# Causal attention in pairs of heads: first scores on two 64-row tiles, outputs in one bank copied by VectorE

## What was changed

The first scores of both heads of a pair are taken together. The stack of head 0 lies in rows 0 to 71 as before, that of head 1 begins at row 64, with its last eight rows at row 0 and its maxima at row 8. First scores use rows 0 to 63 for head 0 and rows 64 to 127 for head 1, so eight of the nine products of parts enter the maximum; the second scores still use all. Each head has a place of two banks, the outputs of both halves share one bank one after the other and VectorE copies them; units go by halves of the queries, not by key tiles; TensorE's list is new. The last pair's additions of head 1 by VectorE move into its last step.

```diff
+PAIR_PLACES = (((0, 0, 3, 0), (1, 0, 3, 24), (2, 0, 3, 48)),
+               ((0, 0, 3, 64), (1, 0, 3, 88), (2, 0, 2, 112), (2, 2, 3, 0)))
+PAIR_SHIFT = (72, 8)
...
-    SMALL, LARGE, S2, OB = 0, 1, 3, 6
+    S1, S2, OB = (0, 2), 4, 7
+    HALF = 64
...
-    units = [(kt, c) for kt in range(KTS) for c in range(CH) if kt * P < (c + 1) * GROUP]
+    units = [(kt, c) for c in range(CH) for kt in range(KTS) if kt * P < (c + 1) * GROUP]
...
-    turns = list(range(10)) + ["sums"] + list(range(10, 15)) + ["max"] + list(range(15, 2 * NU))
-    order = [3, 5, 1, 7, 2, 6, 0, 4]
+    turns = list(range(13)) + ["sums", "max"] + list(range(13, 2 * NU))
+    order = [3, 7, 0, 4, 6, 5, 2, 1]
...
-            def first_scores(i, m):
-                qt, bank = max_banks(m)
-                maxed.wait(pe, i.times(NQ, m - 2))
...
+            def first_scores(i, g):
+                qt = order[g]
+                maxed.wait(pe, i.times(NQ, 2 * g - 1))
+                last = qt * P // GROUP
+                for c in range(last + 1):
                     n = min(GROUP, (qt + 1) * P - c * GROUP)
...
+                    for h in (0, 1):
+                        rows = slice(h * HALF, (h + 1) * HALF)
+                        op = nc.tensor.matmul(ps[:, S1[h] + c, 0:n], qs[i.slot(4)][rows, h, qt * P:(qt + 1) * P],
+                                              ks[i.slot(4)][rows, h, c * GROUP:c * GROUP + n], start=True, stop=True)
+                        if c == last:
+                            op.then_inc(s1_mm.sem, 1)
...
+                second(0, 3)
                 first(0)
...
                 if three:
                     weigh(i - 3, COUPLES - 1)
...
+                second(3, 6)
+                first(1)
+                if two:
+                    weigh(j, 0)
+                second(6, 10)
                 first(2)
+                if two:
+                    weigh(j, 1)
+                second(10, 13)
                 first(3)
+                if three:
+                    sum_up(i - 3)
+                if there(n, 1):
+                    turn_shift(i - 1)
+                second(13, 16)
                 first(4)
                 if two:
+                    weigh(j, 2)
+                second(16, 19)
                 first(5)
                 if two:
                     weigh(j, 3)
+                second(19, 22)
+                first(6)
                 if two:
                     weigh(j, 4)
                 second(22, 24)
+                first(7)
...
-                nc.scalar.activation(o_out[:, c, :], ps[:, OB + c, :],
-                                     ACT.Copy).then_inc(o_read.sem, 1)
...
+            def read_output(h, c, o_read, first):
+                pv_mm.wait(dve, h.times(2 * NU, 2 * units.index(((c + 1) * GROUP // P - 1, c)) + 1))
+                if not first:
+                    dve.wait_ge(stored[c], h.times(16))
+                nc.vector.tensor_copy(o_out[:, c, :], ps[:, OB, :]).then_inc(o_read.sem, 1)
...
+                    if m == 2 and there(n, 3):
+                        read_output(i - 3, 1, o_read1, n == 3)
+                    if m == 6 and there(n, 2):
+                        read_output(i - 2, 0, o_read0, n == 2)
```

More of the change, by code:

```diff
@@ L1439, in load_stack_pair @@
     for n in (0, 1):
-        for r in range(PARTS):
-            rows = slice(r * PARTS * HD, (r + 1) * PARTS * HD)
+        for r, first, end, at in PAIR_PLACES[n]:
+            rows = slice(at, at + (end - first) * HD)
             q = S.q_parts[bass.ds(b, 1), r, bass.ds(h + n, 1), :, :].rearrange("b h d t -> (b h) d t")
-            sp.dma_start(q_stack[rows, n, :], q.broadcast_to([PARTS, HD, SEQ])).then_inc(loaded, 16)
-            k = S.k_parts[bass.ds(b, 1), :, bass.ds(h + n, 1), :, :].rearrange("b a h d t -> (b a) (h d) t")
+            sp.dma_start(q_stack[rows, n, :], q.broadcast_to([end - first, HD, SEQ])).then_inc(loaded, 16)
+            k = S.k_parts[bass.ds(b, 1), first:end, bass.ds(h + n, 1), :, :].rearrange("b a h d t -> (b a) (h d) t")
             sp.dma_start(k_stack[rows, n, :], k).then_inc(loaded, 16)
@@ L1454, in attend_pairs @@
     VD = LATENT
-    SMALL, LARGE, S2, OB = 0, 1, 3, 6
+    S1, S2, OB = (0, 2), 4, 7
+    HALF = 64
     RING2 = 3
-    units = [(kt, c) for kt in range(KTS) for c in range(CH) if kt * P < (c + 1) * GROUP]
+    units = [(kt, c) for c in range(CH) for kt in range(KTS) if kt * P < (c + 1) * GROUP]
     NU = len(units)
-    FIRST = CH
-    ADDS = NU - FIRST
+    added_units = [u for u, (kt, c) in enumerate(units) if kt > 0]
+    ADDS = len(added_units)
     COUPLES = NU // 2
     RING = 5
-    turns = list(range(10)) + ["sums"] + list(range(10, 15)) + ["max"] + list(range(15, 2 * NU))
-    order = [3, 5, 1, 7, 2, 6, 0, 4]
+    turns = list(range(13)) + ["sums", "max"] + list(range(13, 2 * NU))
+    order = [3, 7, 0, 4, 6, 5, 2, 1]
     NQ = 2 * KTS
-    LOADS = 16 * (4 * PARTS + 1)
+    LOADS = 16 * (2 * sum(len(p) for p in PAIR_PLACES) + 1)
     NP = HEADS // 2
@@ L1497, in weights @@
     def weights(j, u, h):
[L1499 to L1502, removed]
+        o, (kt, c) = offset(u), units[u]
+        if kt == 0:
+            return acc[:, j.slot(2), h, c, o:GROUP]
+        return prob[:, added_units.index(u) % RING, h, o:GROUP]
     BOTH = slice(0, 2)
@@ L1525, in add @@
         if kt == 1:
-            pv_mm.wait(eng, j.times(2 * NU, 2 * c + last))
+            pv_mm.wait(eng, j.times(2 * NU, 2 * units.index((0, c)) + last))
         else:
-            wait_for_added(eng, j, units.index((kt - 1, c)) - FIRST, last)
+            wait_for_added(eng, j, added_units.index(units.index((kt - 1, c))), last)
         sums = acc[:, j.slot(2), heads, c, offset(u):GROUP]
@@ L1549, in wait_for_bank @@
             at -= RING2
-    def max_banks(m):
-        qt = order[m % KTS]
-        return qt, (SMALL if qt * P < GROUP else LARGE)
     def run(eng, step):
@@ L1588, in tensor @@
                 s.open(pe)
-            def first_scores(i, m):
-                qt, bank = max_banks(m)
-                maxed.wait(pe, i.times(NQ, m - 2))
-                q, k = qs[i.slot(4)], ks[i.slot(4)]
-                h = m // KTS
-                for c in range(CH):
-                    n = min(GROUP, (qt + 1) * P - c * GROUP)
[L1597 to L1600, removed]
+            def first_scores(i, g):
[3 more added lines that the diff above has]
+                for c in range(last + 1):
+                    n = min(GROUP, (qt + 1) * P - c * GROUP)
+                    for h in (0, 1):
[4 more added lines that the diff above has]
+                            op.then_inc(s1_mm.sem, 1)
             def second_scores(j, t):
@@ L1620, in weigh @@
                     if kt == 0:
-                        (o_read0, o_read1)[c].wait(pe, j.times(1, -1))
+                        if c == 0:
+                            o_read1.wait(pe, j.times(1, -1))
+                        else:
+                            o_read0.wait(pe, j.times(1))
                     for h in (0, 1):
                         v = vs[j.slot(4)][:, h, kt * VD:(kt + 1) * VD]
-                        nc.tensor.matmul(ps[h * VD:(h + 1) * VD, OB + c, offset(u):GROUP], v, weights(j, u, h),
+                        nc.tensor.matmul(ps[h * VD:(h + 1) * VD, OB, offset(u):GROUP], v, weights(j, u, h),
                                          start=kt == 0, stop=kt == (c + 1) * GROUP // P - 1).then_inc(pv_mm.sem, 1)
@@ L1628, in sum_up @@
                 for h in (0, 1):
-                    wait_for_added(pe, j, NU - FIRST - 1, h)
+                    wait_for_added(pe, j, ADDS - 1, h)
                 wait_for_bank(pe, "sums", j.c + 1)
@@ L1661, in second @@
                             second_scores(j, u)
+                second(0, 3)
                 first(0)
-                second(0, 3)
-                first(1)
-                second(3, 4)
                 if three:
                     weigh(i - 3, COUPLES - 1)
-                second(4, 5)
+                second(3, 6)
[3 more added lines that the diff above has]
+                second(6, 10)
                 first(2)
-                second(5, 7)
+                if two:
+                    weigh(j, 1)
+                second(10, 13)
                 first(3)
-                second(7, 8)
+                if three:
[3 more added lines that the diff above has]
+                second(13, 16)
                 first(4)
                 if two:
-                    weigh(j, 0)
+                    weigh(j, 2)
+                second(16, 19)
                 first(5)
[L1678 to L1699, removed]
                 if two:
                     weigh(j, 3)
[L1702 to L1705, removed]
+                second(19, 22)
+                first(6)
                 if two:
                     weigh(j, 4)
-                first(15)
                 second(22, 24)
+                first(7)
             project.wait_for_banks(pe)
@@ L1714, in scalar @@
         def scalar(act):
```

(66 more changed lines are left out.)

## The program it belongs to

```python
q = (x @ Wq + bq).reshape(Bv, Tv, N_HEAD, HEAD_DIM)
k = (x @ Wk + bk).reshape(Bv, Tv, N_HEAD, LATENT)
v = (x @ Wv + bv).reshape(Bv, Tv, N_HEAD, LATENT)
qc = jnp.einsum('bthd,dl->bthl', q, Wc)
att = jnp.einsum('bthl,bshl->bhts', qc, k) * SCALE
causal = jnp.tril(jnp.ones((Tv, Tv), dtype=bool))
att = jnp.where(causal[None, None], att, -jnp.inf)
att = jax.nn.softmax(att, axis=-1)
y = jnp.einsum('bhts,bshl->bthl', att, v).reshape(Bv, Tv, N_HEAD * LATENT)
return y @ Wo + bo
```

## Where the time went without the edit

| what | value |
|---|---|
| median of 3 runs | 3000.92 us (2997.91 to 3005.27) |
| the profiled execution | 2998.27 us, span 2996.3 us |
| PE busy over the span | 2470.6 us (82%) |
| DVE busy | 2301.4 us (77%) |
| ACT busy | 1892.1 us (63%) |
| POOL busy | 1221.7 us (41%) |
| mean granted TensorE clock | 0.945 |

### One profiled run, no edit

One profiled execution on the slowest core, in us unless ns is written; L12 is line 12 of the kernel. 1 busy time (PEld: TensorE's weight loads), 2 busy tenths in 40 slices (PEclk: granted clock), 3 DMA queues, 4 the chain that ended last, 5 costly groups with the idle time before them and its releaser, 6 DMA issues. The chain is left out here.

```text
span 2996.3 us, 43398 instructions
## 1 busy us (share of the span) xinstructions
PE 2470.6 (82%) x13082; PEld 1084.4 (36%) x13254; DVE 2301.4 (77%) x4200; ACT 1892.1 (63%) x3760; POOL 1221.7 (41%) x1394
## 2 busy tenths in 40 slices
PE   6897799999999799969999999996845565665666
PEld 4544222222222354424444444375721111111266
DVE  7778788888888467866666666676459999999963
ACT  2213588888888511216666666604649999999764
POOL 2015433433334201528889888911732020200036
PEclk9999899999999999979999999996979999999879
DMA  4002322222232200552222222264221111111123
GB/s 102 1 1 80 95 75 75 75 75 75 75 107 90 81 1 1 194 175 77 86 87 88 88 89 90 80 210 141 79 79 43 43 42 43 42 43 32 36 72 91
DMA packets 193925, 229.11 MB, mean 76 GB/s; under 512 B 55824, under 2 KB 122128, under 8 KB 193248
## 3 DMA queue, kind: packets, MB, share of 16 engines
q1 hardware_dynamic: 158960, 193.15, 20.0%
q0 software_dynamic: 31360, 30.05, 4.0%
q10 hardware_dynamic: 3376, 3.15, 0.4%
HBM read 139.72 MB, written 87.95 MB: 76 GB/s over the span
## 5 line engine op out<-in xcount | busy, mean ns | idle before, releaser
L1350 DVE TENSOR_REDUCE neg_max<-ps 128x1 f32<-128x1024 f32 x512 | 601.9, 1219 | 98.7 <-PE ps L1243 91.0
L1323 ACT ACTIVATE prob<-ps 128x512 f32<-128x512 f32 x1024 | 556.3, 601 | 93.8 <-PE ps L1257 80.4
L2650 DVE TENSOR_REDUCE neg_max<-ps 128x1 f32<-128x1024 f32 x512 | 581.1, 1208 | 13.5 <-PE ps L2444 13.4
L2520 ACT ACTIVATE ps<-ps,neg_max 128x1024 f32<-128x1024 f32 x512 | 557.3, 1090 | 23.3 <-DVE neg_max L2650 22.5
L1530 POOL TENSOR_TENSOR acc<-acc,prob 128x512 f32<-128x512 f32 (+3 forms) x320 | 535.3, 1692 | 64.8 <-PE ps L1624 31.6
L1779 DVE CUSTOM_DVE_ANT_0 ps<-ps,mask_strip 128x512 f32<-128x512 f32 (+7 forms) x512 | 382.4, 776 | 222.0 <-PE ps L1598 222.0
L2444 PE MATMUL ps<-k_stack,q_stack 128*128 128x512 bf16 x1000 | 322.9, 408 | 245.8 <-ACT ps L2520 225.0
L1738 ACT ACTIVATE prob<-ps 128x512 f32<-128x512 f32 (+3 forms) x640 | 270.6, 474 | 210.1 <-PE ps L1612 149.7
L1257 PE MATMUL ps<-q_stack,k_stack 128*128 128x512 bf16 x946 | 293.2, 386 | 11.5 <-DMA k_low<-k_parts 4.7
L1267 PE MATMUL ps<-prob,v 128*32 128x512 f32 x2048 | 281.3, 621 | 3.6 <-ACT prob L1323 0.7
L2444 PEld LDWEIGHTS ps<-k_stack,q_stack 128*128 128x128 bf16 x1024 | 62.3, 99 | 501.7 <-ACT ps L2520 423.8
(11 more groups left out here) (368 smaller groups left out, 3911.0 us busy)
## 6 DMA issues: line engine op xcount, KB each, us to landing
q_stack<-q_parts SPq DMA_DIRECT2D x576, 48.0 KB
k_stack<-k_parts SPq DMA_DIRECT2D x576, 48.0 KB
o_quads<-o_out SPq DMA_DIRECT2D x64, 256.0 KB
v<-v_wide SPq DMA_DIRECT2D x32, 512.0 KB
o_pairs<-o_out SPq DMA_DIRECT2D x64, 256.0 KB
num<-o_pairs SPq DMA_DIRECT2D x8, 2048.0 KB, 8.3
q_parts<-parts SPq DMA_DIRECT2D x24, 384.0 KB, 2.8
k_parts<-parts SPq DMA_DIRECT2D x24, 384.0 KB, 2.9
```

Of the source, the lines that this page charges most:

```text
L1323: nc.scalar.activation(prob[:, m % RING, :], ps[:, bank(m), :], ACT.Exp).then_inc(exped.sem, 1)
L1350: nc.vector.tensor_reduce(neg_max[:, i.slot(2), m:m + 1], ps[:, first:first + 2, :].rearrange("p b n -> p (b n)"), AX.X, ALU.max, negate=T ...
L2520: nc.scalar.activation(s, s, ACT.Exp, bias=neg_max[:, n % 2, qt:qt + 1], accum_out=sums[:, cols(n * KTS + qt, 1)]).then_inc(summed.sem, 1)
L2650: nc.vector.tensor_reduce(neg_max[:, n % 2, qt:qt + 1], ps[:, first:first + 2, :], AX.XY, ALU.max, negate=True).then_inc(maxed.sem, 1)
```

## Timing with the edit

Run time stayed within half a per cent, up by 0.41%.

The kernel after the change takes 3013.52 us (median of 9 runs, 3007.21 to 3020.49), the kernel before 3001.38 us (median of 10). The ratio is 1.0041, with a 95% interval of 1.003 to 1.0052: slower by 12 us, where 34 us less had been forecast.

The account below looks back on a forecast made before the run. TensorE was taken to bound the causal stage at 19.2 us a pair; 2.1 off gives 17.1, meetings of three engines make it 18.1, so 1.1 less for about 31 pairs, 34 us: 2966 us, range 2942 to 2993.

Parts of the forecast that it names:

- TensorE bounds the stage before: Causal stage, kernel before: TensorE is the limit, busy 99.4 of 100 us; GpSimd 89.5, VectorE 65.2, ScalarE 61.5.
- Side by side takes 2.1 us a pair off TensorE, down to 17.1: First scores of a pair: about 4.1 us one after the other, 2.1 side by side; TensorE from 19.2 to about 17.1.
- the forecast step of -1.1 us a pair: Causal stage: a pair goes from 19.2 to 18.1 us, 1.1 us less for about 31 pairs, 34 us.
- The maxima become a chain: First scores wait for both heads' maxima before; VectorE idles eight times a pair, some 4.6 us on 12.5, 17.1 in all.
- the meetings of TensorE, VectorE and GpSimd add 1.0 us a pair: Causal stage: three engines at about 17.1 us, each in fixed order, meet now and then, so a pair takes 18.1 us.
- GpSimd's floor of 17.2 us: Causal stage: GpSimd's additions, untouched by the change, set a floor of 17.2 us a pair.
- The copies fit in VectorE's gaps: VectorE in the causal stage: the two copies fit in its idle gaps, some 4.6 us a pair.
- the ends were left as they were: Start and end of the causal stage: taken as unchanged in the forecast.
- The way to the other side: TensorE and VectorE out of step, 0.3 us more at eight meetings: 20.5 us a pair, about 3040 us; slower given 0.09.

## Looking back

### Why the prediction was wrong

**The main cause.** Putting the first scores of two heads side by side on 64 rows saves TensorE time, and the change pays it back in two ways. The first is that every passage of TensorE between a product on 64 rows and one on the whole array costs 0.095 us, and 9 such passages a pair are new. The second is the new order with its banks, in which TensorE waits some 1.1 us a pair where it had hardly waited before: 0.54 us behind ScalarE's copy of the sums, 0.36 us for VectorE's maxima and 0.21 us for an exponential (read in the kernel of the table's second row). Three timed steps lead from before to after:

| kernel | time | a pair | step |
|---|---|---|---|
| before | 3001.4 us | 19.33 us | |
| the new order, banks and copies, first scores one after the other on 72 rows | 3037.6 us | 20.26 us | +0.93 us: the order and its waits |
| the same on 64 rows | 3058.5 us | 20.86 us | +0.60 us: changes between 64 rows and the whole array |
| after: 64 rows, two heads side by side | 3013.5 us | 19.49 us | -1.37 us: side by side |

The sum is +0.16 us a pair. The middle two take head 1's first scores from head 0's stack, with the same columns. The times come from several chips, on which the kernel before took 2999.7 to 3001.8 us. The three steps are measured; the division of the 0.93 us among the waits is read from one trace.

**TensorE bounds the stage before: right.** It was busy 99.4 of 100 us. When the maxima were narrowed and the additions halved in the kernel after, the pair still took 18.97 us, so it is TensorE's list there too, though it is no longer full of work: 0.76 us of it are the waits behind the copy of the sums and the exponential.

**Side by side takes 2.1 us a pair off TensorE, down to 17.1: the step that failed.** The sum held only what is taken away. It took rows of the full attention as proof, where two products on 64 rows follow the two before them after 0.23 us, and did not read what stands at the border of such a block: 0.15 us from a 128-column product on all rows to one on 64, against 0.06 us to one on 72. Changing 72 rows to 64 in the kernel before, and nothing else, made it 74 us slower (3075.8 us). This term, 0.86 us a pair by count and 0.60 as measured, was missing. (The measured one is smaller because TensorE, slowed by it, waits 0.30 us less for maxima.) The saving itself was too large as well: 1.37 us arrived when nothing but side by side was changed. Products of 512 columns follow each other after 0.215 us in this stage, not 0.23, so there were 1.9 us to save and not 2.1. Most of the rest met VectorE: with the two heads side by side TensorE stands 0.25 us a pair longer between the mask products and the first scores behind them, which wait for maxima, and with the maxima cut to 128 keys the kernel after gains 0.52 us a pair. Of the 1.26 us between the forecast step of -1.1 us a pair and the measured +0.16, 0.60 is the missing term, 0.73 the smaller saving, and the waits come out 0.07 below the forecast.

The Trainium skill says it on the page "TensorEngine Tiling (Array Packing)", section "Key Properties": "Changing tiling mode (not just tile) drains the TensorE". It gives no price; the traces agree and give 0.095 us at the full granted clock of 1.00 (2.4 GHz), in both directions.

**The maxima become a chain, and the meetings of TensorE, VectorE and GpSimd add 1.0 us a pair: the size was right, the mechanism only in part, so the size was in part luck.** The new order alone, with the columns of before and no products on 64 rows, took 0.93 us more a pair than the kernel before. The chain is there: at the start of the layer, where first scores run alone, a pair went from 16.1 to 19.0 us, because the next products wait for both heads' maxima and no second place stands ready. (TensorE's granted clock was 0.54 there before and 0.50 after, the lower level of 1.2 GHz for most of the time, so these waits are longer than in the steady pairs.) With the maxima cut to 128 keys the kernel after gained 0.52 us a pair and 23 us in all. But of the 1.1 us that TensorE waits in the new order alone, the maxima are 0.36 us and GpSimd nothing; the largest part, 0.54 us, stands behind ScalarE's copy of the sums, which the forecast had not in its sum. Taking that wait out of the kernel after, with the sums moved away from the turning of the maxima, gave 0.03 us a pair: 0.22 us of waiting came back ahead of the sums, and the move cost a change of form more and a longer way out of the sums. ScalarE's exponentials narrowed gave 0.09 us, the additions halved nothing.

**GpSimd's floor of 17.2 us: wrong as a floor, without effect.** It never bound the pair. With its additions halved the kernel stayed at 3012.4 us.

**The copies fit in VectorE's gaps, and the ends were left as they were.** The copies take 0.69 us each on VectorE; that they cost nothing wasn't tried, and the price of 0.93 us holds them. The ends were not as before: about 8 of the 12 us of loss come from the first pairs and from the last additions, which end 39.8 us after the start of the last maximum in place of 35.6.

**The way to the other side** that the forecast named (TensorE and VectorE out of step, 3040 us) gave the right direction and not the mechanism: in the trace after, TensorE stands waiting for maxima at two of the eight groups of first scores (0.22 and 0.17 us), not at all eight. That the new order without row tiles takes 3037.6 us is a coincidence of numbers; from there the passages to 64 rows cost 21 us and side by side won 45.

### What to carry to other kernels

Before products go on row tiles, count how often TensorE would pass between a tile and the whole array, and look in the trace at the distance between starts at such a border, not only inside the block: here nine passages at 0.095 us took back over 40% of what two tiles side by side gave. Group tile products so that each block is long against that price; by these numbers, an estimate that no run tried by itself, a block of 128 columns side by side (0.05 us saved) loses. And charge a saving that needs more banks with the double buffering that it gives up; where the two engines run alone, at the start of the stage, it shows most plainly, but look at the granted clock there before its size is carried over. When an order is new, go along the list of the limiting engine in the trace and compare each distance between starts with the shortest of its kind: the 1.1 us of waits stood at four places.

### What the runs showed of the hardware

- A passage of TensorE between all rows and 64 rows costs 0.095 us in either direction (151 against 54 ns, 148 against 55 ns behind 128 columns); 72 rows count as the whole array. The same price stands at the borders of the products on 64 columns of the array in both kernels: 0.525 us from the last f32 product of 512 columns to a bf16 one on the whole array, where 0.42 us pass to the next of its own kind.
- Two products on different halves of the rows start 3 to 4 ns apart and take the time of one, from 128 to 512 columns.
- On GpSimd an addition that waits for the one just before it starts 143 ns after that one's end; in the order of before, where one of the other half lies between, it starts 40 to 60 ns ahead of the recorded end. Eight additions a pair stand in such a chain after and four before. It cost nothing here, since GpSimd had the time.
